# The end of a graph-attention kernel: the last batch's residual moved to TensorE, its neighbour's normalisation to GpSimd

## The edit

TensorE adds x of the last batch (b = 1) into its bank ahead of the attention product, by multiplying the transposed high and low parts of x, which it holds, by an identity matrix. VectorE then takes the statistics of b = 1 from the bank and normalises out of it; its add is gone. GpSimd normalises b = 0 in VectorE's place. ScalarE's order is Ln, Ln, Exp, Exp in place of Ln, Exp, Ln, Exp. The last pair's load of x is cut to b = 0. The identity is made on GpSimd at the start.

```diff
+        ones, identity = sb("ones", [P, P]), sb("identity", [P, P], F32R)
...
-                    sp.dma_start(x_in[s][:, :, :], x_q[q + 1, :, :, :]).then_inc(x_loaded[s], 16)
+                    used = slice(0, 2 if there(r, k + 2) else 1)
+                    sp.dma_start(x_in[s][:, used, :], x_q[q + 1, :, used, :]).then_inc(x_loaded[s], 16)
...
+            def add_last_x():
+
+                pe.wait_ge(identity_set, 1)
+                pe.wait_ge(residual_done, pairs * 2 - 4)
+                for h, parts in enumerate((last_a21, (xo_hi[1][:, A22, :, last_n], xo_lo[1][:, A22, :, last_n]))):
+                    for c in range(2):
+                        to = attended[1][:, h * HALF + c * P:h * HALF + (c + 1) * P]
+                        for t, part in enumerate(parts):
+                            nc.tensor.matmul(to, part[:, c, :], identity[:, :], start=h == c == t == 0, stop=False,
+                                             skip_group_check=True)
...
                 last_product(x_of(A22), w_of(A12, 0, HALF + P), y_c[:, 0:HALF + P])
+                add_last_x()
 
                 pe.wait_ge(p_lo_done, pairs - 1)
...
-                    nc.tensor.matmul(attended[b], last_p_hi[:, b, :], v_hi[1][:, cols], start=True, stop=False)
+                    nc.tensor.matmul(attended[b], last_p_hi[:, b, :], v_hi[1][:, cols], start=b == 0, stop=False,
+                                     skip_group_check=b == 1)
...
             act.wait_ge(last_normalised[0], 1)
-            last_root(0, square_sum[1][:, 0:1], 1.0 / d)
+            last_ln(0, square_sum[1][:, 0:1], 1.0 / d)
             act.wait_ge(moments_done, 1)
-            last_root(1, last_moments[:, 1:2], 1.0)
+            last_ln(1, last_moments[:, 1:2], 1.0)
+            last_root(0)
+            last_root(1)
...
             dve.wait_ge(attn_done, pairs * 2)
-            add(x_in[3][:, 1, :], attended[1], x_in[3][:, 1, :]).then_inc(residual_done, 1)
-            dve.wait_ge(residual_done, pairs * 2)
-            nc.vector.bn_stats(last_stats[:, :], x_in[3][:, 1, :]).then_inc(stats_done, 1)
+            nc.vector.bn_stats(last_stats[:, :], attended[1]).then_inc(stats_done, 1)
             dve.wait_ge(stats_done, 1)
             nc.vector.bn_aggr(last_moments[:, :], last_stats[:, :]).then_inc(moments_done, 1)
-            dve.wait_ge(last_rstd, 1)
-            nc.vector.tensor_scalar(x_in[3][:, 0, :], x_in[3][:, 0, :], neg_mean[1][:, 0:1], rstd[1][:, 0:1],
-                                    ALU.add, ALU.mult).then_inc(last_normalised[3], 1)
             dve.wait_ge(last_rstd, 2)
-            nc.vector.tensor_scalar(x_in[3][:, 1, :], x_in[3][:, 1, :], last_moments[:, 0:1], rstd[1][:, 1:2],
+            nc.vector.tensor_scalar(x_in[3][:, 1, :], attended[1], last_moments[:, 0:1], rstd[1][:, 1:2],
                                     ALU.subtract, ALU.mult).then_inc(last_normalised[4], 1)
...
+            nc.gpsimd.memset(ones[:, :], 1.0).then_inc(ones_set, 1)
+            pool.wait_ge(ones_set, 1)
+            nc.gpsimd.affine_select(identity[:, :], ones[:, :], [[-1, P]], ALU.is_equal, 0.0, 0, 1).then_inc(identity_set, 1)
...
+            pool.wait_ge(own_mean, 2)
+            pool.wait_ge(last_rstd, 1)
+            nc.gpsimd.tensor_scalar(x_in[3][:, 0, :], x_in[3][:, 0, :], neg_mean[1][:, 0:1], rstd[1][:, 0:1],
+                                    ALU.add, ALU.mult).then_inc(last_normalised[3], 1)
```

More of the change, by code:

```diff
@@ L234, in graph_attention_layernorm @@
         exponent_set, zeros_set = sem("exponent_set"), sem("zeros_set")
+        ones_set, identity_set = sem("ones_set"), sem("identity_set")
         wq_hi_done, wk_hi_done, wqk_split = sem("wq_hi_done"), sem("wk_hi_done"), sem("wqk_split")
@@ L784, in last_pairs @@
                     pe.wait_ge(last_v_hi, b + 2)
-                    nc.tensor.matmul(attended[b], last_p_hi[:, b, :], v_hi[1][:, cols], start=True, stop=False)
-                    nc.tensor.matmul(attended[b], last_p_lo[:, b, :], v_hi[1][:, cols], start=False, stop=False)
+                    nc.tensor.matmul(attended[b], last_p_hi[:, b, :], v_hi[1][:, cols], start=b == 0, stop=False,
+                                     skip_group_check=b == 1)
+                    nc.tensor.matmul(attended[b], last_p_lo[:, b, :], v_hi[1][:, cols], start=False, stop=False,
+                                     skip_group_check=b == 1)
                     pe.wait_ge(last_v_lo, b + 2)
-                    nc.tensor.matmul(attended[b], last_p_hi[:, b, :], v_lo[1][:, cols], start=False, stop=True
-                                     ).then_inc(attn_done, 1)
+                    nc.tensor.matmul(attended[b], last_p_hi[:, b, :], v_lo[1][:, cols], start=False, stop=True,
+                                     skip_group_check=b == 1).then_inc(attn_done, 1)
             pe.wait_ge(zeros_set, 1)
@@ L1329, in _, with last_ln, last_root @@
             square_one(1, 0, 3)
-            def last_root(b, variance, scale):
+            def last_ln(b, variance, scale):
+                nc.scalar.activation(last_log[:, b:b + 1], variance, ACT.Ln, bias=eps[:, :], scale=scale
+                                     ).then_inc(last_log_done, 1)
+            def last_root(b):
                 one = slice(b, b + 1)
-                nc.scalar.activation(last_log[:, one], variance, ACT.Ln, bias=eps[:, :], scale=scale).then_inc(last_log_done, 1)
                 act.wait_ge(last_log_done, b + 1)
```

## The program it belongs to

```python
# x: (128, 128, 512) f32, adj: (128, 128, 128) int32, three 512x512 weights
q, k, v = x @ wq, x @ wk, x @ w
alpha = maximum(einsum('bno,bmo->bnm', q, k), 0) * (adj != 0)
alpha = softmax(alpha, axis=1)
x = layernorm(x + einsum('bnm,bmo->bno', alpha, v), axis=-1)    # no scale, no shift, eps 1e-5
```

## Where the time went without the edit

| what | value |
|---|---|
| time, median of 3 runs (lowest to highest) | 134.16 us (133.81 to 134.87) |
| the profiled execution: its own time | 133.84 us |
| the profiled execution: span of its slowest core (all cores) | 132.1 us (130.6 to 132.1) |
| mean granted TensorE clock of the slowest core | 0.986 of full speed |
| busy share of the span: TensorE / VectorE / ScalarE / GpSimd | 94% / 80% / 64% / 60% |
| chain of waits that ended last: TensorE / VectorE / DMA / ScalarE | 82% / 8% / 4% / 2% |

### One profiled run, no edit

How to read it: one execution, slowest core, us unless ns; L and a number is a source line. 1 busy time by engine, 2 the same in 40 slices (tenths; PEclk the granted TensorE clock), 3 DMA queues, 4 the chain that set the end, 5 groups by cost and what they waited for, 6 DMA issues and landing times.

```text
span 132.1 us, 2324 instructions; the slowest of 8 cores (130.6 to 132.1 us)
## 1 busy us (share of the span) xinstructions
PE 124.4 (94%) x756; PEld 111.7 (85%) x756; DVE 105.4 (80%) x237; ACT 84.4 (64%) x212; POOL 78.7 (60%) x102
## 2 busy tenths in 40 slices
PE   6899999999999999999999999999999999999920
PEld 2277878788999988889899999999999999998910
DVE  0168599869999799799799695979937778699891
ACT  4122497878330697664784997577476899869750
POOL 0000000899999999997868996455132659912960
PEclk9999999999999999999999999999999999999995
DMA  3899998830000002816246413801276053053065
GB/s 53 190 269 223 364 208 322 210 150 0 2 0 5 0 2 69 330 22 234 101 163 197 122 40 118 204 0 40 105 169 171 2 197 121 0 182 141 0 252 225
DMA packets 7851, 17.18 MB, mean 130 GB/s; under 512 B 672, under 2 KB 1696, under 8 KB 7840
## 3 DMA queue, kind: packets, MB, share of 16 engines
q1 hardware_dynamic: 7696, 16.78, 42.6%
q10 hardware_dynamic: 144, 0.26, 0.5%
HBM read 12.85 MB, written 4.19 MB: 129 GB/s over the span
## 4 chain that ended last, share of the span: by engine, by line
PE 82%; DVE 8%; DMA 4%; issue 2%; ACT 2%; DVEq 0%; ACTq 0%
PE banks L457 65%; PE banks L797 7%; PE banks L706 7%; DMA wqk_raw<-in_wqk 4%; DVE wy_lo L1351 2%; PE banks L803 2%; DVE xo_lo L1351 1%; PE banks L718 1%; DVE p_lo L1496 1%; DVE last_stats L1849 1%; DVE m_lo L1351 1%; DVE x_in L1354 0%; ACT wy_hi L1166 0%; DVE x_in L1856 0%; PE banks L821 0%
## 5 line engine op out<-in xcount | busy, mean ns | idle before, releaser
L457 PE MATMUL banks<-xo_hi,m_hi 128*128 128x256 f32 (+1 forms) x88 | 27.5, 312 | 0.0
L457 PE MATMUL banks<-xo_lo,m_hi 128*128 128x256 f32 (+1 forms) x88 | 27.4, 312 | 0.0
L457 PE MATMUL banks<-xo_hi,m_lo 128*128 128x256 f32 (+1 forms) x88 | 27.4, 311 | 0.0
L457 PE MATMUL banks<-wy_hi,xo_hi 128*128 128x384 f32 (+1 forms) x80 | 26.3, 328 | 0.1
L457 PE MATMUL banks<-wy_hi,xo_lo 128*128 128x384 f32 (+1 forms) x80 | 26.1, 326 | 0.0
L457 PE MATMUL banks<-wy_lo,xo_hi 128*128 128x384 f32 (+1 forms) x80 | 26.0, 326 | 0.0
L457 PEld LDWEIGHTS banks<-xo_hi,m_hi 128*128 128x128 f32 x88 | 16.5, 188 | 1.2
L457 PEld LDWEIGHTS banks<-xo_hi,m_lo 128*128 128x128 f32 x88 | 16.5, 188 | 1.1
L457 PEld LDWEIGHTS banks<-xo_lo,m_hi 128*128 128x128 f32 x88 | 16.5, 188 | 1.1
L1863 POOL TENSOR_TENSOR wy_lo<-w_raw,wy_hi 128x512 fp32r<-128x512 f32 x2 | 2.5, 1298 | 22.6 <-ACT wy_hi L1107 22.6
L457 PEld LDWEIGHTS banks<-wy_hi,xo_hi 128*128 128x128 f32 x80 | 15.1, 188 | 1.1 <-issue 0.5
(11 more groups left out here) (181 smaller groups left out, 327.2 us busy)
## 6 DMA issues: line engine op xcount, KB each, us to landing
x_in<-in_x SPq DMA_DIRECT2D x8, 512.0 KB, 4.9
raw<-in_xt SPq DMA_DIRECT2D x6, 512.0 KB, 4.8
out_y<-x_in SPq DMA_DIRECT2D x6, 512.0 KB, 3.4
wqk_raw<-in_wqk SPq DMA_DIRECT2D x3, 512.0 KB, 8.5
w_raw<-in_w SPq DMA_DIRECT2D x2, 512.0 KB, 14.5
wqk_raw<-in_xt SPq DMA_DIRECT2D x2, 512.0 KB, 6.2
adj_in<-in_adjt SPq DMA_DIRECT2D x8, 128.0 KB, 5.5
out_y<-x_in SPq DMA_DIRECT2D x3, 256.0 KB, 2.1
```

Of the source, the lines that this page charges most:

```text
L457: last = nc.tensor.matmul(to, lt[:, c, :], rt[:, c, :], start=opens and c == n == 0, stop=c == 1 and n == 2, skip_group_check=not opens)
```

## Measured

Change in run time: +1.0%.

| | before | after |
|---|---|---|
| median of 10 runs (lowest to highest) | 134.56 us (133.65 to 135.76) | 135.71 us (134.63 to 136.50) |
| ratio, 95% interval | | 1.0105 (1.0070 to 1.0139), slower by about 1% |
| the profiled execution: span of its slowest core (all cores) | 132.1 us (130.6 to 132.1) | 134.1 us (131.4 to 134.1) |

The ratio is worth 1.4 us, between 0.9 and 1.9. Run again later, the changed kernel took 135.44 us against 134.46 of the kernel before: 1.0080 (1.0037 to 1.0124), or 1.1 us. In the runs behind the figures further down some executions took longer, most of them near 147 us with cores at a granted clock near 0.82; the medians count every execution, the ratios and intervals leave these out.

A forecast was written before the change was run, and what follows sets the result against it. The last twelve microseconds were taken as bound by waits through TensorE, then VectorE and ScalarE. From 134.16 us, matmul delay 0.2 or 1.4 less a 0.3 gain gave 134.0 or 135.3 (weight 0.6); forecast 135.0, range 133.6 to 135.7.

The forecast's parts named there:

- two cases: Eight narrow matmuls on TensorE: cost by columns, 0.2 us delay, 134.0; or nearly as wide ones, 1.4, 135.3 (chance 0.6).
- strongest slow case: Full 0.23 us paid for each of eight matmuls, and statistics from the bank gaining under 0.3 us: 135.8 us.
- Whatever delays TensorE there delays the end by as much: Last twelve microseconds: waits run through TensorE without a gap until its last matmuls, so its delay reaches the end whole.
- The eight matmuls: Matmuls of 128 columns added on TensorE: 0.5 us if cost goes with columns, 1.7 if each costs nearly a wide one.
- The gap ahead of the attention: On TensorE ahead of the attention: a gap of 0.27 us that the narrow matmuls fill, the rest being delay.
- ScalarE's 0.4 us: Behind the last matmul: statistics 0.7 us earlier, but ScalarE's last Exp only 0.4 us earlier, near 128.25 for 128.66.
- The normalisation out of PSUM: Final normalisation on VectorE: 0.68 us, taken from the add, in place of 0.55, so 0.13 lost.
- The failed step: At the end, GpSimd's normalisation of b = 0 ends about when VectorE's does; the end gains some 0.3 us.
- The rival that the kernel starts later: At the kernel's start, the identity and changed loads delay the first stages, causing the loss; no chance was given.

The follow-up runs named there:

- the TensorE part alone: Changed kernel with its GpSimd and ScalarE parts undone, narrow matmuls and reading from the bank kept: 134.94 us, 1.0057 of the kernel before.
- the GpSimd and ScalarE parts alone: Kernel before with b = 0 normalised by GpSimd and ScalarE's order Ln, Ln, Exp, Exp, no narrow matmuls: 134.69 us against 133.97, 1.0044.

## Review

### Why the prediction missed: two costs behind the last matmul were left out or too small

The change made the kernel 1.05% slower: 135.71 us against 134.56 (0.7% to 1.4%). The prediction said 135.0, within 1%, range 133.6 to 135.7. The main cause is that eight narrow matmuls delay TensorE's chain by 0.74 us, and that what the change wins behind the last matmul (the last normalisation starts 0.41 us earlier) is more than given back there: 0.55 us because the two last stores now start together, and 0.26 us because the last normalisation reads its PSUM bank in place of SBUF. Together that is 1.1 us in the last stretch, from the last 384-column matmul ahead of the new ones to the end.

Some of the distance lies outside the mechanism. The prediction counted from 134.16 us, the median of three executions of the kernel before; over ten it was 134.56. Its two cases, 134.0 and 135.3, weighted by 0.4 and 0.6, give 134.8 and not 135.0, and its range ended below the 135.8 of its own strongest slow case. And that 135.0 came so close is luck in part: it holds a delay of 1.1 us on TensorE (135.0 - 134.16 + 0.3), 0.4 more than the 0.74 measured, and this hid much of what was missing behind the last matmul.

- **"Whatever delays TensorE there delays the end by as much": right.** With the narrow matmuls issued twice, the attention started 0.89 us later behind the last 384-column matmul than in the changed kernel, and the end came 0.92 us later.
- **The eight matmuls: 0.5 us or 1.7 us was predicted, 0.85 was measured** (121.29 to 122.14 us), one every 0.11 us. Neither reading was right: the cost doesn't fall with the columns below 256 (256 columns follow each other every 0.12 us), nor does it rise to that of a 512-column matmul (0.23). Each of these matmuls has weights of its own. The Trainium skill (TensorE: Matmul & The Clock Gate, "LDWEIGHTS (loading the stationary operand)") puts a weight load at its columns divided by 1.2 in ns, 107 ns for 128; eight would be an estimated 0.86 us by that page. The trace agrees in the pace: the weight loads too start 0.11 us apart, though each is listed with 0.19. That it is the load that sets the pace was not tested by a run.
- **The gap ahead of the attention: 0.27 us was to hide a part of the delay, 0.11 did.** The 0.27 was idle time of the weight load, not of the matmuls. In the kernel before the matmuls themselves started 0.28 us apart around it, where 384-column ones follow each other every 0.17. So 0.74 us of the 0.85 arrived; the forecast's two cases had 0.2 and 1.4.
- **ScalarE's 0.4 us: right.** The last normalisation starts 2.04 us behind the last matmul, 2.45 before. The new order alone gains nothing: with Ln, Ln, Exp, Exp and the statistics as late as before it stayed at 2.45. With the earlier statistics, the old order and b = 0 back on VectorE it was 2.31. There ScalarE's last Exp ends 2.23 us behind the last matmul, 2.00 in the changed kernel, so most of the other 0.27 us is the order.
- **The normalisation out of PSUM, taken as 0.68 us from an add of the same shape: 0.81.** It is the bank: with b = 0 left out, and so nothing beside it on GpSimd, the instruction still took 0.81 us; out of SBUF it took 0.55. The add, which reads the bank as well, was no measure for it. The Trainium skill (VectorE: DVE Perf Modes, "Why PSUM operands drop a tier") says that a PSUM operand in fp32 holds VectorE to its plain rate. The trace agrees in direction, 0.55 to 0.81 us.
- **The failed step: "GpSimd's normalisation of b = 0 ends about when VectorE's does", and with that "the end gains some 0.3 us".** The first half was right (both ended within 0.05 us), and just that is what cost: the stores, 0.60 us apart before, were issued together, and from the issue of b = 1's store to the end it took 3.13 us in place of 2.58. With b = 0's normalisation and store left out it took 2.53; with b = 0 back on VectorE, and the stores 0.72 apart, 2.56. The prediction's sum stopped at the end of the computing and had no term for the stores. Behind the last matmul the kernel lost 0.38 us (6.00 against 5.62) where a gain of 0.3 was forecast. With the delay that was measured, 0.74, and the gain as forecast the sum would have come to 0.4 us; the last stretch shows 1.1.

Left open: the measured 1.4 us is 0.3 more than the last stretch shows; the interval reaches from 0.9 to 1.9, and the second comparison gave 1.1. Ahead of the last stretch the cores scatter: in the changed kernel the first product of x and a weight starts at 17.3 to 20.1 us, and the last 384-column matmul stands at 118.5 to 121.1. The rival that the kernel starts later, because of the identity and the cut load, can be judged by the core spans of all the executions that the ratios use, averaged over the eight cores. In the second comparison they grew by 1.2 us, where the last stretch grew by 1.1; with the TensorE part alone by 0.9 (0.8), with the GpSimd and ScalarE parts alone by 0.6 (0.6), with b = 0 left out by 0.5 (0.5). That leaves about 0.1 us for a later start. Only with the narrow matmuls issued twice did the spans grow by more, 2.5 us against 2.1, over four executions; why is open.

### What to carry to other kernels

Carry the sum past the last arithmetic to the end of the last store: two engines that finish together send two transfers off together, and the stagger that a slower order had was worth 0.55 us here. Work moved onto the engine that the chain runs through cost its full length here, less only the true gap between that engine's own instructions (0.85 us less 0.11), not the idle time of its weight loads (0.27). And take the price of an instruction from a row with the same operation and the same memory on each side; another operation of the same shape was 0.13 us off.

### What the runs showed of the hardware

- At a granted clock of 1.00 in the stretch (2.4 GHz), fp32r matmuls of 128 columns, each with its own 128x128 weights, follow each other every 0.11 us, hardly faster than those of 256 columns (0.12).
- `bn_stats` of 128x512 f32 takes 0.69 us out of the bank as out of SBUF, while the normalising tensor_scalar goes from 0.55 to 0.81.
- GpSimd's normalisation of 128x512 took 0.77 us while VectorE normalised out of the bank, and 1.03 while VectorE normalised out of SBUF beside it.
- Two small activations on ScalarE (128x1) that don't wait for each other start 0.20 us apart, though each lists 0.29.
